# Pass B of an attention block cut into quarter steps, one between every two steps of pass A

## The chip, the cores and the metric

The kernel runs on all 8 cores of one Trainium2 chip. Every core runs the same program on its own share of the batch (2 sequences of 2048 tokens of the 16), with no exchange between cores. The metric is the device time of the slowest core in microseconds. A core has TensorE (PE, matmuls), VectorE (DVE), ScalarE (ACT), GpSimd (POOL) and SyncE (SP, which issues the DMAs). Each works through its own instruction queue, and they meet through semaphores.

## The reference

A "macaron" layer: half a feed-forward block, attention, half a feed-forward block, each on a layer norm and each added to x. Only the attention is touched. Its softmax is computed block by block over the keys, and the running output is divided by the running sum at **every** block (`o_new = (alpha * o + p @ v) / l_new`), which is not the ordinary softmax:

```python
x = x + 0.5 * ffn(layernorm(x), w_gate, w_up, w_down)
x = x + attn(layernorm(x), Wq, Wk, Wv, Wo)
x = x + 0.5 * ffn(layernorm(x), w_gate, w_up, w_down)
...
def step(carry, kv):                      # 32 blocks of 64 keys
    s = einsum('bhnqd,bhkd->bhnqk', qb, kj) * scale
    m_new = maximum(m, s.max(axis=-1))
    p = exp(s - m_new[..., None])
    alpha = exp(m - m_new)
    l_new = alpha * l + p.sum(axis=-1)
    o_new = (alpha[..., None] * o + p @ vj) / l_new[..., None]
```

There are 16 heads of 64 elements, 2048 queries and 2048 keys for each sequence. The feed-forward blocks have ternary weights and 8-bit activations.

## The kernel before

`build_program` writes the instruction queue of every engine by hand: `b.emit` appends an instruction to one engine's queue, `b.wait` appends a wait on a semaphore to it, and each engine runs its queue in that order. `mm_group` emits matmuls into one of eight PSUM banks after waiting until that bank was last read (`bev<bank>`), and ticks `bmm<bank>`; `evac` emits the instruction that reads the bank, after waiting for `bmm<bank>`, and ticks `bev<bank>`. Stages follow one another with barriers: feed-forward, then for each of the two sequences layer norm and projections, `attn_heads`, output projection, then feed-forward again.

`attn_heads` treats a head in two passes.

- **Pass A** (`passA_mm_max` and `passA_sum`) needs 64 steps: 16 query chunks of 128 (`qc`) by 4 key chunks of 512 (`kq`). A step is one matmul into bank 0 or 1 (L964), a maximum over each block of 64 keys on DVE (L973), the running maximum over the blocks so far (L979), its negation on ACT (L985), the exponential of the whole bank with that bias on ACT (L990), and the sums over each block on DVE (L999). The sum of step i is emitted behind the maximum of step i+1.
- **smalls_augT** turns block maxima and sums into one additive correction for each query and block (exponentials and logarithms on ACT, scans on DVE), and writes it with 16 transposes through banks 2 and 3 (L1081) into the second half of `q_aug`. A matmul of `k_aug` and `q_aug` then gives the corrected score at once.
- **Pass B** (`passB_kc`) takes 16 key chunks of 128 (`kc`). Each has four S matmuls of 512 queries into banks 2 and 3 by turns (L1104), four exponentials on ACT into the buffer `ppt` (L1113), and four PV matmuls that add into banks 4 to 7 (L1121). All four PV matmuls stand behind all four exponentials. `passB_tail` copies banks 4 to 7 to `o_fm` on ACT (L1137).

Pass B of head h-1 is woven into pass A of head h. `passA_loop` (L1147) counts pass-A steps in `i`, and after every fourth it emits one whole `passB_kc`; after the loop come `passB_tail` and `smalls_augT`. Head 0 runs pass A alone, and after the last head pass B runs alone (L1173 on). So each sequence has 15 woven heads, and a core 30.

Where each thing stands in the queues matters for the change. In PE's queue a woven group reads: four A matmuls, four S matmuls, four PV matmuls. In ACT's: four times (negation, exponential of A), then four exponentials of B. Since S matmul 2 needs bank 2 back, only two S matmuls can run ahead of the exponentials.

The waits of a step are few: exponential B waits also for the PV matmuls that last read its `ppt` buffer, two `kc` back (semaphore `pv`).

Of the kernel before, what the change touches and what calls it, by code (L numbers as in the profile page):

```python
# [11 lines left out]
AF = mybir.ActivationFunctionType  # L12
# [5 lines left out]
H = 16  # L18
# [103 lines left out]
def build_program():  # L122
    b = Builder()
# [63 lines left out]
    ps = [e(nc.psum_tensor(f"psbank{i}", [128, 512], F32)) for i in range(8)]  # L187
# [3 lines left out]
    bank_ev = [0] * 8  # L191

    def mm_group(matmuls, bank):
        b.wait("tensor", f"bev{bank}", bank_ev[bank])
        for m in matmuls[:-1]:
            b.emit("tensor", m)
        v = b.emit("tensor", matmuls[-1], tick=f"bmm{bank}")
        bank_mm[bank] = v
        return v

    def evac(eng, fn, bank):
        b.wait(eng, f"bmm{bank}", bank_mm[bank])
        v = b.emit(eng, fn, tick=f"bev{bank}")
        bank_ev[bank] = v
        return v
# [718 lines left out]
    def attn_heads(Ba, Bh, sq, tag, vdone):  # L924
        o_fm, v_tm, k_fm, q_fm = Ba.o_fm, Ba.v_tm, Ba.k_fm, Ba.q_fm
        p0a, ppt = Bh.p0a, Bh.ppt
# [13 lines left out]
        def prologue(h):  # L940
            pi = h % 2
            ch = h // 2
            qof = 64 * pi
            ka, qa = k_aug2[pi], q_aug2[pi]
            if h >= 2:
                b.wait("vector", f"{tag}pB", pB_vals[h - 2])
            if h == 0:
                for nm, v in vdone:
                    b.wait("vector", nm, v)
            b.emit("vector", lambda E, ch=ch, qof=qof, ka=ka: E.tensor_copy(  # L950
                ka[qof:qof + 64, :], k_fm[qof:qof + 64, ch, :]))
            b.emit("vector", lambda E, ch=ch, qof=qof, qa=qa: E.tensor_copy(
                qa[qof:qof + 64, :], q_fm[qof:qof + 64, ch, :]),
                tick=f"{tag}aug")
            augv[h] = b.semval(f"{tag}aug")
# [40 lines left out]
        def passA_sum(qc, kq, ev):  # L996
            bk = kq % 2
            b.wait("vector", f"bev{bk}", ev)
            b.emit("vector", lambda E, qc=qc, kq=kq: E.tensor_reduce(  # L999
                sc_E[:, qc, kq * 8:(kq + 1) * 8],  # L1000
                p0a[:, kq * 512:(kq + 1) * 512].rearrange(
                    "p (a x) -> p a x", a=8), AX.X, ALU.add),
                tick=f"{tag}v")

        def smalls_augT(h):
            pi = h % 2
            aof = 64 * (1 - pi)
            qa = q_aug2[pi]
            vA = b.semval(f"{tag}v")
            b.wait("vector", f"{tag}v", vA)  # L1010
            b.emit("vector", lambda E: E.tensor_sub(
# [77 lines left out]
        def passB_pre(h):  # L1089
            b.wait("tensor", f"{tag}aug", augv[h])  # L1090
            if h == 0:
                b.wait("tensor", f"{tag}ind", 32)
            for pvb in (4, 5, 6, 7):
                b.wait("tensor", f"bev{pvb}", bank_ev[pvb])

        def passB_kc(h, kc):
            pi = h % 2
            ch = h // 2
            ka, qa = k_aug2[pi], q_aug2[pi]
            sp = kc % 2  # L1100
            for qq in range(4):
                bk = 2 + qq % 2
                mm_group([
                    (lambda E, kc=kc, qq=qq, bk=bk, ka=ka, qa=qa: E.matmul(  # L1104
                        ps[bk][:], ka[:, kc * 128:(kc + 1) * 128],
                        qa[:, qq * 512:(qq + 1) * 512],
                        start=True, stop=True))], bk)
                if kc >= 2:
                    b.wait("scalar", f"{tag}pv", b.semval(f"{tag}pv") - 1)
                else:  # L1110
                    b.wait("scalar", f"{tag}pv", b.semval(f"{tag}pv"))
                ev = evac("scalar", lambda E, qq=qq, bk=bk, sp=sp:
                          E.activation(  # L1113
                              ppt[sp][:, qq * 512:(qq + 1) * 512],
                              ps[bk][:], AF.Exp), bk)
            b.wait("tensor", f"bev{2}", bank_ev[2])
            b.wait("tensor", f"bev{3}", bank_ev[3])
            for qq in range(4):
                pvb = 4 + qq
                b.emit("tensor", lambda E, kc=kc, qq=qq, sp=sp,  # L1120
                       h=h, pi=pi, pvb=pvb: E.matmul(  # L1121
                           ps[pvb][64 * pi:64 * pi + 64, :],
                           v_tm[:, kc, h * 64:(h + 1) * 64],
                           ppt[sp][:, qq * 512:(qq + 1) * 512],
                           start=(kc == 0), stop=(kc == 15),
                           tile_position=(0, 64 * pi)))
            b.tick_last("tensor", f"{tag}pv")

        def passB_tail(h):
            pi = h % 2  # L1130
            ch = h // 2
            pvv = b.semval(f"{tag}pv")
            for qq in range(4):
                pvb = 4 + qq
                b.wait("scalar", f"{tag}pv", pvv)
                v2 = b.emit("scalar", lambda E, qq=qq, ch=ch, pi=pi,
                            pvb=pvb: E.copy(  # L1137
                                o_fm[64 * pi:64 * pi + 64, ch,
                                     qq * 512:(qq + 1) * 512],
                                ps[pvb][64 * pi:64 * pi + 64, :]),  # L1140
                            tick=f"bev{pvb}")
                bank_ev[pvb] = v2
            b.wait("sync", f"{tag}pv", pvv)
            b.emit("sync", lambda E: E.nop(), tick=f"{tag}pB")
            pB_vals[h] = b.semval(f"{tag}pB")

        def passA_loop(h, hB=None):  # L1147
            pend = None
            i = 0
            for qc in range(16):  # L1150
                for kq in range(4):
                    ev = passA_mm_max(h, qc, kq)
                    if pend is not None:
                        passA_sum(*pend)
                    pend = (qc, kq, ev)
                    if hB is not None and i % 4 == 3:
                        passB_kc(hB, i // 4)
                    i += 1
            passA_sum(*pend)

        for h in range(H):
            prologue(h)
            if h == 0:
                passA_loop(h)
            else:
                passB_pre(h - 1)
                passA_loop(h, hB=h - 1)
                passB_tail(h - 1)
            smalls_augT(h)
        passB_pre(H - 1)  # L1170
        for kc in range(16):
            passB_kc(H - 1, kc)
        passB_tail(H - 1)  # L1173
        heads_done = [(f"bev{i}", bank_ev[i]) for i in (4, 5, 6, 7)]
        return heads_done
# [52 lines left out]
    for sq, tag in ((0, "a0"), (1, "a1")):  # L1228
        ln_scope = mkscope()
        Bl = attn_ln_bufs(ln_scope)  # L1230
        vdone = attn_ln_qkv(Ba, Bl, sq, tag)
        barrier()
        ln_scope.close()
        hd_scope = mkscope()
        Bh = attn_head_bufs(hd_scope)
        hdone = attn_heads(Ba, Bh, sq, tag, vdone)
        barrier()
        hd_scope.close()
        wo_scope = mkscope()
        Bw = attn_wo_bufs(wo_scope)  # L1240
        sta = attn_wo(Ba, Bw, sq, tag, hdone)
        barrier(done=sta)
        wo_scope.close()
# [54 lines left out]
```

How the kernel before makes its waits and increments, by code:

```python
    def emit(self, eng, fn, tick=None, tickn=1):  # L57
        if tick is None:
            self.q[eng].append(fn)
            self.last_tick[eng] = None
            return None
        h = self.sem(tick)
        self.semctr[tick] += tickn
        val = self.semctr[tick]
        self.q[eng].append(lambda E, f=fn, h=h, n=tickn: f(E).then_inc(h, n))
        self.last_tick[eng] = (tick, val)
        return val
# [1 line left out]
    def tick_last(self, eng, name, n=1):  # L69
        if self.last_tick[eng] is not None:
            return self.emit(eng, lambda E: E.nop(), tick=name, tickn=n)
        h = self.sem(name)
        self.semctr[name] += n
        val = self.semctr[name]
        last = self.q[eng][-1]
        assert not isinstance(last, tuple)
        self.q[eng][-1] = (lambda E, f=last, h=h, m=n: f(E).then_inc(h, m))
        self.last_tick[eng] = (name, val)
        return val
# [26 lines left out]
            def body(E):  # L106
                for item in self.q[engname]:
                    if isinstance(item, tuple):
                        _, h, val = item
                        E.wait_ge(h, val)
                    else:
                        item(E)
```

## Time and profile before

| | |
|---|---|
| time before, median of 3 runs | 15763.49 us (15762.86 to 15798.78) |
| the profiled execution's own time | 15831.45 us |
| its span, slowest core (core 4) | 15829.8 us |
| span of the 8 cores | 15704.1 to 15829.8 us |
| mean granted TensorE clock | 0.673 to 0.677 |
| busy share of the span: PE, DVE, ACT | 45%, 43%, 30% |
| the chain that ended last: DVE, PE, issue, ACT, DMA | 33%, 32%, 12%, 11%, 9% |

The profile shows one execution on the slowest core. Busy times are of instructions; a matmul's end is modelled, and neighbouring matmuls overlap in the records, so starts are more reliable than ends. The granted clock is a share of 2.4 GHz: 0.50 is the level of 1.2 GHz, 1.00 that of 2.4, and a value between is a stretch with both. A few matmul records are missing from the trace.

### The profile page before, as it was taken

Reading aid. Unit: us, or ns where it says so; the run is one execution under the profiler, and the core shown is the slowest. Engines: PE = TensorE matmul, PEld = TensorE weight load, DVE = VectorE, ACT = ScalarE, POOL = GpSimd, SP = SyncE. Lnnn points to the kernel's source line nnn. Section 1 sums busy time; section 2 is a strip of 40 time slices with the busy share of each in tenths; the row PEclk is TensorE's granted clock in tenths of the full one; section 3 lists DMA queues with packets and bytes.
Section 4 is the critical chain, followed back from the end, with each engine's and each line's share of the span. In section 5 each row is a group of like instructions: output and inputs, shape, how many; then the busy total and the mean of one; then the engine's idle time right before and its main releaser. Section 6 shows DMA issues by size and latency. Waiting matters only on the chain.

```text
span 15829.8 us, 103417 instructions; the slowest of 8 cores (15704.1 to 15829.8 us)
## 1 busy us (share of the span) xinstructions
PE 7148.1 (45%) x23394; PEld 2573.5 (16%) x23820; DVE 6858.8 (43%) x12428; ACT 4795.3 (30%) x8372; POOL 6.3 (0%) x12
## 2 busy tenths in 40 slices
PE   0000555555536444444444544444444455555555
PEld 0000222222222100001001200010001122222222
DVE  4665333333343444444442254444444333333333
ACT  0111222222213444444443244444444322222222
POOL 0000000000000000000000000000000000000000
PEclk9999777777766555555556655555555577777777
DMA  3110222222210000000001100000000022222222
GB/s 88 61 64 32 75 79 77 78 78 79 78 60 22 0 1 0 0 0 1 0 0 52 35 0 1 0 0 0 1 0 0 19 85 77 78 76 77 77 76 80
DMA packets 431021, 637.01 MB, mean 40 GB/s; under 512 B 49120, under 2 KB 311392, under 8 KB 426336
## 3 DMA queue, kind: packets, MB, share of 16 engines
q1 hardware_dynamic: 426208, 621.97, 12.4%
q0 software_dynamic: 4224, 8.39, 0.4%
q8 instruction: 223, 3.65, 0.1%
q14 instruction: 366, 3.00, 0.1%
HBM read 554.80 MB, written 83.89 MB: 40 GB/s over the span
## 4 chain that ended last, share of the span: by engine, by line
DVE 33%; PE 32%; issue 12%; ACT 11%; DMA 9%; another core or an unknown queue 2%; DVEq 1%; ACTq 0%; SPq 0%; POOLq 0%
PE psbank L594 11%; DVE t L973 9%; PE psbank L1121 6%; DMA t<-wd_q 4%; ACT t L1113 4%; DVE t L999 3%; PE psbank L1104 3%; PE psbank L722 3%; PE psbank L691 2%; DVE t L680 2%; DVE stats L625 2%; PE psbank L896 2%; PE psbank L964 2%; PE psbank L1081 1%
## 5 line engine op out<-in xcount | busy, mean ns | idle before, releaser
L973 DVE TENSOR_REDUCE t<-psbank 128x8 f32<-128x512 f32 x2048 | 1400.9, 684 | 2542.2 <-PE psbank L964 2536.6
L594 PE MATMUL psbank<-t 128*128 128x512 bf16 x8030 | 1799.1, 384 | 37.8 <-ACT t L565 17.5
L964 PE MATMUL psbank<-t 64*128 64x512 bf16 x2048 | 1126.6, 598 | 1485.5 <-ACT t L990 1477.4
L990 ACT ACTIVATE t<-psbank,stats 128x512 f32<-128x512 f32 x2048 | 1407.0, 687 | 312.3 <-ACT stats L985 17.6
L1104 PE MATMUL psbank<-t 128*128 128x512 bf16 x1922 | 1006.9, 594 | 1035.4 <-ACT t L1113 1011.4
L999 DVE TENSOR_REDUCE t<-t 128x8 f32<-128x512 f32 x2048 | 1404.4, 686 | 43.8 <-ACT t L990 35.2
L1113 ACT ACTIVATE t<-psbank 128x512 bf16<-128x512 f32 x2048 | 1106.3, 594 | 229.8 <-PE psbank L1104 196.7
L985 ACT ACTIVATE stats<-t 128x1 f32<-128x1 f32 x2048 | 415.0, 203 | 2479.6 <-DVE t L979 2479.4
L1121 PE MATMUL psbank<-t 128*64 128x512 bf16 x2048 | 945.9, 616 | 432.7 <-ACT t L1113 432.7
L691 PE MATMUL psbank<-idtf,t 128*128 128x128 f32 x2048 | 424.0, 365 | 1504.3 <-DVE t L680 1463.8
L722 PE MATMUL psbank<-t 128*128 128x512 bf16 x4000 | 952.3, 381 | 302.5 <-DMA t<-wd_q 271.3
L611 DVE SCALAR_TENSOR_TENSOR t<-psbank,stats,t 128x512 f32<-128x512 f32 x512 | 384.5, 751 | 1501.5 <-PE psbank L594 1500.5
L594 PEld LDWEIGHTS psbank<-t 128*128 128x128 bf16 x8192 | 806.8, 99 | 1028.7 <-issue 93.4
L561 PE MATMUL psbank<-idtf,t 128*128 128x128 f32 x512 | 124.2, 424 | 1291.9 <-DVE t L552 1291.9
L653 ACT ACTIVATE t<-t,stats 128x4096 f32<-128x4096 f32 x64 | 237.4, 3710 | 1415.0 <-DVE stats L638 1190.3
L1081 PE MATMUL psbank<-idtf,t 128*128 128x128 f32 x512 | 228.3, 446 | 919.5 <-DVE t L1076 919.5
L734 DVE SCALAR_TENSOR_TENSOR t<-psbank,stats,t 128x512 f32<-128x512 f32 x128 | 85.7, 743 | 1243.8 <-PE psbank L722 1243.8
L964 PEld LDWEIGHTS psbank<-t 64*128 64x128 bf16 x2048 | 172.4, 103 | 2569.2 <-issue 2568.2
L691 PEld LDWEIGHTS psbank<-idtf,t 128*128 128x128 f32 x2048 | 316.3, 189 | 1616.1 <-issue 1603.2
L452 ACT ACTIVATE dump<-t 128x1024 f32<-128x1024 f32 x64 | 67.6, 1057 | 1679.7 <-DMA t<-x2d 888.1
L328 PE MATMUL psbank<-stats,ones_c 128*1 128x6 f32 x6 | 0.6, 168 | 1249.2 <-DVE stats L324 1249.2
L722 PEld LDWEIGHTS psbank<-t 128*128 128x128 bf16 x4096 | 369.1, 97 | 881.2 <-issue 515.4
(156 smaller groups left out, 7088.7 us busy)
## 6 DMA issues: line engine op xcount, KB each, us to landing
t<-wg_q SPq DMA_DIRECT2D x128, 1024.0 KB, 5.5
t<-wu_q SPq DMA_DIRECT2D x128, 1024.0 KB, 5.4
t<-wd_q SPq DMA_DIRECT2D x512, 256.0 KB, 2.6
t<-x1d SPq DMA_DIRECT2D x64, 512.0 KB, 3.8
t<-wgT SPq DMA_DIRECT2D x1, 16384.0 KB, 52.3
t<-wuT SPq DMA_DIRECT2D x1, 16384.0 KB, 54.9
t<-wdT SPq DMA_DIRECT2D x1, 16384.0 KB, 54.3
t<-x SPq DMA_DIRECT2D x8, 2048.0 KB, 12.4
```

What stands on the lines that cost most here:

```text
L594: (lambda E, ic=ic, tc=tc, wp=wp, bk=bk: E.matmul(ps[bk][:], xq_fm[:, ic, tc * 128:(tc + 1) * 128], wbuf[:, wp, ic], start=(ic == 0), stop ...
L691: E.transpose(ps[tb][:, j * 128:(j + 1) * 128], gu[:, tc, oc * 128:(oc + 1) * 128], idtf[:]))
L722: E.matmul(ps[bk][:], hq_fm[:, oc, tc * 128:(tc + 1) * 128], wdbuf[:, wp, dc * 512:(dc + 1) * 512], start=(oc == 0), stop=(oc == 31)))
L964: E.matmul(ps[bk][:], q_fm[qof:qof + 64, ch, qc * 128:(qc + 1) * 128], k_fm[qof:qof + 64, ch, kq * 512:(kq + 1) * 512], start=True, stop=True,
L973: E.tensor_reduce(sc_B[:, qc, kq * 8:(kq + 1) * 8], ps[bk][:].rearrange("p (a x) -> p a x", a=8), AX.X, ALU.max))
L985: E.activation(stats[:, nmcol:nmcol + 1], sc_Mq[:, qc, kq:kq + 1], AF.Copy, bias=0.0, scale=-1.0))
L990: E.activation(p0a[:, kq * 512:(kq + 1) * 512], ps[bk][:], AF.Exp, bias=stats[:, nmcol:nmcol + 1], scale=1.0), bk)
L999: b.emit("vector", lambda E, qc=qc, kq=kq: E.tensor_reduce(sc_E[:, qc, kq * 8:(kq + 1) * 8], p0a[:, kq * 512:(kq + 1) * 512].rearrange("p ...
L1081: b.emit("tensor", lambda E, tb=tb: E.transpose(ps[tb][:, 0:128], aughl[:], idtf[:]))
L1104: (lambda E, kc=kc, qq=qq, bk=bk, ka=ka, qa=qa: E.matmul(ps[bk][:], ka[:, kc * 128:(kc + 1) * 128], qa[:, qq * 512:(qq + 1) * 512], start= ...
L1113: E.activation(ppt[sp][:, qq * 512:(qq + 1) * 512], ps[bk][:], AF.Exp), bk)
L1121: h=h, pi=pi, pvb=pvb: E.matmul(ps[pvb][64 * pi:64 * pi + 64, :], v_tm[:, kc, h * 64:(h + 1) * 64], ppt[sp][:, qq * 512:(qq + 1) * 512], s ...
```

## The change

Pass B is issued in quarters. `passB_kc` becomes `passB_sub(h, kc, qq)`: one S matmul, one exponential, a wait of PE for that exponential, and one PV matmul. The loop of pass A emits one such quarter after each of its first 56 steps, instead of a whole `passB_kc` after every fourth of 64. The eight quarters that remain (kc 14 and 15) and `passB_tail` form `passB_rest`, which `smalls_augT` emits first of all through `tail_cb`. The last head's pass B, which runs alone, uses the quarters too. The wait of the exponential for its `ppt` buffer is emitted once for each kc, at its first quarter. The number of matmuls, exponentials and reductions is the same.

```diff
-        def smalls_augT(h):
+        def smalls_augT(h, tail_cb=None):
...
+            if tail_cb is not None:
+                tail_cb()
             vA = b.semval(f"{tag}v")
...
-        def passB_kc(h, kc):
+        def passB_sub(h, kc, qq):
...
-            for qq in range(4):
-                bk = 2 + qq % 2
-                mm_group([ ... S matmul ... ], bk)
+            bk = 2 + qq % 2
+            mm_group([ ... S matmul ... ], bk)
+            if qq == 0:
                 if kc >= 2:
                     b.wait("scalar", f"{tag}pv", b.semval(f"{tag}pv") - 1)
                 else:
                     b.wait("scalar", f"{tag}pv", b.semval(f"{tag}pv"))
-                ev = evac("scalar", ... exponential of one bank ..., bk)
-            b.wait("tensor", f"bev{2}", bank_ev[2])
-            b.wait("tensor", f"bev{3}", bank_ev[3])
-            for qq in range(4):
-                pvb = 4 + qq
-                b.emit("tensor", ... PV matmul qq ...)
-            b.tick_last("tensor", f"{tag}pv")
+            ev = evac("scalar", ... exponential of one bank ..., bk)
+            pvb = 4 + qq
+            b.wait("tensor", f"bev{bk}", ev)
+            b.emit("tensor", ... PV matmul qq ...)
+            if qq == 3:
+                b.tick_last("tensor", f"{tag}pv")
...
-                    if hB is not None and i % 4 == 3:
-                        passB_kc(hB, i // 4)
+                    if hB is not None and i < 56:
+                        passB_sub(hB, i // 4, i % 4)
                     i += 1
             passA_sum(*pend)
+
+        def passB_rest(h):
+            for j in range(56, 64):
+                passB_sub(h, j // 4, j % 4)
+            passB_tail(h)
...
                 passA_loop(h, hB=h - 1)
-                passB_tail(h - 1)
-            smalls_augT(h)
+            smalls_augT(h, tail_cb=(
+                (lambda hh=h - 1: passB_rest(hh)) if h >= 1 else None))
         passB_pre(H - 1)
         for kc in range(16):
-            passB_kc(H - 1, kc)
+            for qq in range(4):
+                passB_sub(H - 1, kc, qq)
         passB_tail(H - 1)
```

## Rows read from the trace of the kernel before

**Rows 1.** Busy time by stretch, the loop of head 1 of the first sequence.

```profile
core 4: us, PE busy (x) PEld busy (x) DVE busy (x) ACT busy (x) POOL busy (x), PEclk, DMA share, GB/s
5137.00:5319.00 182.00, 91.28 (x181) 18.38 (x184) 90.07 (x191) 87.61 (x189) 0.00 (x0) 0.50 0.00 0
```

**Rows 2.** The waits inside the same stretch.

```profile
engine line waited for: us in total, times, longest us
DVE t L973 <- PE psbank L964: 84.7, 16, 5.6
...
PE psbank L1104 <- ACT t L1113: 31.2, 15, 2.5
```

**Rows 3.** Timeline of one group of that loop: start, duration, engine, line, operation.

```profile
5206.56 1.03 PE L964 MATMUL psbank<-t 64*128 64x512 bf16 x2
5207.27 0.69 DVE L973 TENSOR_REDUCE t<-psbank 128x8 f32<-128x512 f32 x1 [5.60 <-PE psbank L964]
5208.07 0.16 DVE L979 TENSOR_REDUCE t<-t 128x1 f32<-128x8 f32 x1
...
5208.32 0.20 ACT L985 ACTIVATE stats<-t 128x1 f32<-128x1 f32 x1 [3.72 <-DVE t L979]
5208.67 0.69 ACT L990 ACTIVATE t<-psbank,stats 128x512 f32<-128x512 f32 x1
...
5211.01 0.58 PE L964 MATMUL psbank<-t 64*128 64x512 bf16 x1 [0.92 <-ACT t L990]
...
5211.52 1.04 PE L1104 MATMUL psbank<-t 128*128 128x512 bf16 x2
...
5211.76 0.68 DVE L973 TENSOR_REDUCE t<-psbank 128x8 f32<-128x512 f32 x1
...
5213.18 0.69 ACT L990 ACTIVATE t<-psbank,stats 128x512 f32<-128x512 f32 x1
5213.76 1.07 ACT L1113 ACTIVATE t<-psbank 128x512 bf16<-128x512 f32 x2
...
5215.18 1.08 ACT L1113 ACTIVATE t<-psbank 128x512 bf16<-128x512 f32 x2 [0.34 <-PE psbank L1104]
5216.37 0.18 PEld L1121 LDWEIGHTS psbank<-t 128*64 128x64 bf16 x2 [1.32 <-issue]
5216.40 1.89 PE L1121 MATMUL psbank<-t 128*64 128x512 bf16 x4 [0.84 <-ACT t L1113]
...
5218.22 1.03 PE L964 MATMUL psbank<-t 64*128 64x512 bf16 x2
```

**Rows 4.** Timeline where that loop ends and `smalls_augT` begins.

```profile
5323.61 2.03 ACT L1137 CAST t<-psbank 64x512 bf16<-64x512 f32 x4 [2.12 <-PE psbank L1121]
5325.53 0.26 ACT L1015 ACTIVATE t<-t 128x64 f32<-128x64 f32 x1
```

**Rows 5.** Timeline of pass B alone, early in one sequence, then in the other.

```profile
8502.39 1.88 PE L1121 MATMUL psbank<-t 128*64 128x512 bf16 x4 [0.84 <-ACT t L1113]
...
8504.20 1.03 PE L1104 MATMUL psbank<-t 128*128 128x512 bf16 x2
8504.91 2.30 ACT L1113 ACTIVATE t<-psbank 128x512 bf16<-128x512 f32 x4 [2.67 <-PE psbank L1104]
...
12552.22 1.01 PE L1104 MATMUL psbank<-t 128*128 128x512 bf16 x2 [0.21 <-issue]
...
12606.57 1.02 PE L1121 MATMUL psbank<-t 128*64 128x512 bf16 x4 [0.84 <-ACT t L1113]
12607.53 0.61 PE L1104 MATMUL psbank<-t 128*128 128x512 bf16 x2
12608.01 2.30 ACT L1113 ACTIVATE t<-psbank 128x512 bf16<-128x512 f32 x4 [1.59 <-PE psbank L1104]
...
12620.08 2.04 ACT L1137 CAST t<-psbank 64x512 bf16<-64x512 f32 x4 [1.99 <-PE psbank L1121]
```

**Rows 6.** Busy time by stretch for pass B alone, columns as in rows 1.

```profile
8494.00:8504.00 10.00, 7.17 (x15) 1.71 (x15) 0.00 (x0) 4.37 (x9) 0.00 (x0) 0.50 0.00 0
...
12552.00:12620.00 68.00, 43.12 (x126) 11.44 (x128) 0.00 (x0) 35.00 (x65) 0.00 (x0) 0.85 0.00 0
```

More of the change, by code:

```diff
@@ L1094, in passB_pre @@
                 b.wait("tensor", f"bev{pvb}", bank_ev[pvb])
-        def passB_kc(h, kc):
+        def passB_sub(h, kc, qq):
             pi = h % 2
-            ch = h // 2
             ka, qa = k_aug2[pi], q_aug2[pi]
             sp = kc % 2
-            for qq in range(4):
-                bk = 2 + qq % 2
[L1103 to L1107, printed above, removed]
+            bk = 2 + qq % 2
+            mm_group([
+                (lambda E, kc=kc, qq=qq, bk=bk, ka=ka, qa=qa: E.matmul(
+                    ps[bk][:], ka[:, kc * 128:(kc + 1) * 128],
+                    qa[:, qq * 512:(qq + 1) * 512],
+                    start=True, stop=True))], bk)
+            if qq == 0:
                 if kc >= 2:
@@ L1111, in passB_kc @@
                     b.wait("scalar", f"{tag}pv", b.semval(f"{tag}pv"))
[L1112 to L1115, printed above, removed]
-            b.wait("tensor", f"bev{2}", bank_ev[2])
-            b.wait("tensor", f"bev{3}", bank_ev[3])
-            for qq in range(4):
-                pvb = 4 + qq
[L1120 to L1126, printed above, removed]
-            b.tick_last("tensor", f"{tag}pv")
+            ev = evac("scalar", lambda E, qq=qq, bk=bk, sp=sp:
+                      E.activation(
+                          ppt[sp][:, qq * 512:(qq + 1) * 512],
+                          ps[bk][:], AF.Exp), bk)
+            pvb = 4 + qq
+            b.wait("tensor", f"bev{bk}", ev)
+            b.emit("tensor", lambda E, kc=kc, qq=qq, sp=sp,
+                   h=h, pi=pi, pvb=pvb: E.matmul(
+                       ps[pvb][64 * pi:64 * pi + 64, :],
+                       v_tm[:, kc, h * 64:(h + 1) * 64],
+                       ppt[sp][:, qq * 512:(qq + 1) * 512],
+                       start=(kc == 0), stop=(kc == 15),
+                       tile_position=(0, 64 * pi)))
+            if qq == 3:
+                b.tick_last("tensor", f"{tag}pv")
         def passB_tail(h):
```

## The prediction

> **What bounds the kernel now.** I read the work by stretches first, then the waits inside the stretch that changes, then its timeline. In a loop of an inner head the granted clock is 0.50, so TensorE runs at 1.2 GHz, and no engine is full: PE, DVE and ACT are each busy about half of 182 us [rows 1]. So order and latency set the pace, not one engine's work. The waits of that stretch show a comb: sixteen times DVE waits 5.3 us on average for a pass-A matmul, and PE waits fifteen times about 2 us for the exponentials of pass B [rows 2]. The timeline shows why [rows 3]. One group is four pass-A steps and then one `passB_kc`, and it takes 5218.22 - 5206.56 = 11.66 us. In the first part the four pass-A steps run as a pipeline: the four maxima start from 5207.27 to 5211.76, one each 4.49 / 3 = 1.50 us, because matmul i+1 is issued while DVE and ACT still work on step i. Then pass B has PE and ACT to itself from 5213.76 on, and DVE idles 5.6 us for the next group.
>
> One more thing is to be read there. The first S matmul of pass B (5211.52) finds its two banks free since the block before, yet it starts only behind the pass-A matmul of 5211.01, which waited for ACT. A ready matmul doesn't pass a waiting one: what stands in PE's queue behind a wait shares that wait.
>
> **The change part by part.** In the new loop PE's queue reads, for each of 56 steps: A matmul i, S matmul i, wait for exponential i of pass B, PV matmul i, A matmul i+1. ACT's reads: negate i, exponential A i, exponential B i. The counts of matmuls, activations and reductions stay. So A matmul i+1 stands behind PV i, that behind exponential B i, that behind exponential A i on ACT, that behind the maximum i on DVE, and that behind A matmul i. Nothing of step i+1 can begin before step i has gone through all engines. The step is the sum of these hops, from start to start, at 1.2 GHz:
> - A matmul to its maximum: 5206.56 to 5207.27, 0.71 us [rows 3].
> - Maximum to second maximum (5208.07): 0.80. To the negation (5208.32): 0.25. To exponential A (5208.67): 0.35 [rows 3].
> - Exponential A to exponential B: 5213.18 to 5213.76, 0.58 [rows 3]. S i has long ended then: it starts one matmul behind A i, some 2 us earlier.
> - Exponential B to PV. The last pair begins at 5215.18 and takes 1.08; one of them takes 0.59, so the second starts at 5215.67, and the PV matmuls at 5216.40: 0.73 [rows 3].
> - PV to the next A matmul: four PV take 5218.22 - 5216.40 = 1.82. A matmul of 512 columns streams in 512 / 1.2 GHz = 0.427, and three are no longer there: 0.54 [rows 3].
>
> Sum: 0.71 + 0.80 + 0.25 + 0.35 + 0.58 + 0.73 + 0.54 = 3.96 us per step, four steps 15.84 where the old group takes 11.66. The sum of pass A's exponentials (`passA_sum`, L999) stays hidden: it runs on DVE behind the second maximum and ends well before the next matmul. For 56 steps: 56 x 3.96 = 221.8 against 14 x 11.66 = 163.2, so +58.6 us per head.
>
> Weight loads are part of these hops. In the trace the load of the first PV starts only after the wait, at 5216.37, 0.03 us ahead of its matmul [rows 3]. The Trainium skill ("TensorE: Matmul & The Clock Gate", section "Architectural detail: the array is 16× 32×32, not 1× 128×128") says that PE's queue may pull weight loads ahead of matmuls in flight. If it did so across the new waits, at most 0.03 us of each of the 1,680 steps would go, about 50 us in all; the row shows no such thing behind a wait, and I count nothing.
>
> The end of each head. Steps 56 to 63 of pass A have no pass B beside them and run as the pipeline does. In the old group exponential B starts 5213.76 - 5206.56 = 7.20 us after the first of four A matmuls; with eight it is 7.20 + 4 x 1.50 = 13.2. The eight remaining `passB_sub` then follow one another with S j+1 behind PV j: S to exponential 0.71 (8504.20 to 8504.91) [rows 5], exponential to PV 0.73, PV to next S 0.54 (8502.39 to 8504.20 is 1.81 for four, the same) [rows 5]: 1.98 each. Seven of these, then 0.73 + 0.54 for the last: 13.2 + 13.9 + 1.3 = 28.4 against 2 x 11.66 = 23.3, so +5.1 per head.
>
> Moving the rest inside `smalls_augT` hides nothing. ACT's queue holds these exponentials and the four output copies ahead of the exponential L1015, which the DVE chain needs right after its first small operation. Today L1015 starts at 5325.53, straight behind the copies that begin at 5323.61 [rows 4], and it will stand in the same place. The only DVE work ahead of it is one small subtraction (L1011). No DMA is issued in this part, and SP's only instruction there is the nop of `passB_tail`, which the prologue two heads later reads.
>
> The last head of each sequence is pass B alone. The old form takes 12620.08 - 12552.22 = 67.9 us to its first copy [rows 5]; it overlaps two exponentials with two S matmuls, and its clock rises to 0.85 on average [rows 6]. The new form is 64 serial sub-steps of 1.98: 126.7 us, +58.8 for each of two sequences. I take this at 1.2 GHz because the early stretch of the old form stands at 0.50 though its matmuls are denser [rows 6]; at 2.4 GHz it would be 64 x 1.54 = 98.6.
>
> Sum: 30 x (58.6 + 5.1) = 1911, plus 2 x 58.8 = 118: +2029 us. On the profiled execution's 15831 that is 17860; that execution lies 68 us above the median of 15763 shown, so on the median I forecast 17790 us, 12.9% slower. Everything outside the heads is untouched.
>
> **Bounds.** The step has no row of its own. From below: PV to A can't be less than the matmul itself, 0.427, so 3.85, which takes off 0.11 x 56 x 30 = 190 us. From above: if a lone matmul must drain before another kind begins, PV to A is its whole 0.63 us, which I read from the four (1.89 less 3 x 0.42) [rows 3], plus 0.03 for the load: 0.66, so 4.08, which adds 200 us. I take the middle value because it was read at the very same change of instruction. The last head's clock takes off at most 56 us. That gives 17540 to 17990.
>
> **The rivals.**
> - *The clock rises (2.4 GHz).* The matmuls come more evenly now. Then A to maximum falls to about 0.48 (12607.53 to 12608.01 for S) and PV to A to 0.96 - 3 x 0.213 = 0.32 (12606.57 to 12607.53) [rows 5]: 3.51 per step, 1.54 per sub-step. Per head 56 x 0.45 + 8 x 0.44 = 28.7 less, 30 heads 861, the last heads 56: 16870 us. Against it: the old loop issues twelve matmuls in 11.66 us and stays at 0.50 throughout [rows 1]; the new one issues twelve in 15.84.
> - *The interleaving works (the other side).* If A matmul i+1 started before PV i's wait ended, the step would fall to ACT's own work, 0.35 + 0.58 + 0.58 = 1.51, about DVE's 1.50. A head would be near 64 x 1.51 = 97 us instead of 187, and 30 heads give back 2700: 13180 us with the last heads' loss. The place is PE's queue between exponential B and PV. It decides from where the step is under (163.2 - 5.1 - 3.9) / 56 = 2.75 us. For it speaks that all engines are half idle; against it the S matmul that didn't pass a waiting A [rows 3]. The Trainium skill ("Perfetto Trace Analysis", section "Optimization Strategy") advises to interleave regimes whose busiest engine differs, which is what the diff does on its face; by that rule alone the time would fall as here, and this trace disagrees as far as the queue is concerned.
> - *Lone matmuls cost more* than the tails of groups: the upper bound above, up to 17990 us, or beyond it if waits after each PV cost 0.1 us more on PE: 18160.
> - *No change:* the lost overlap is paid back elsewhere. I find no cover of 2000 us.
>
> **How the numbers follow.** The serial step at 1.2 GHz 83%, costlier lone matmuls 6%, the raised clock 6%, working interleave 3%, no change 2%. The range 17450 to 18100 holds the first two and leaves out the rest. Faster than -0.3%: 3%; within 0.3% (about 47 us, what can be told here): 1%; slower: 96%.
>
> **What would show it.** Right: per step one L973, one L985, one L990 and one L1113 in strict turn, the next L964 only after L1121; steps of 3.96 us; DVE's idle time before L973 near 1680 x (3.96 - 1.7) = 3.8 ms instead of 2.5; granted clock 0.50 in the loop; PE's wait for L1113 before every L1121. Wrong: an L964 between L1104 and its L1121, a step below 3.7 or above 4.2 us, L1015 starting before the last L1137, or a clock over 0.5 in the loop.

## The result, and the profile after

The changed kernel takes 17831 us (median of 8 runs, 17816 to 17857) where the kernel before took 15789 us (8 runs). The ratio is 1.130, with a 95% interval of 1.128 to 1.131. Forecast were 17790 us, 12.9% slower on the median of 15763 us. The difference of the medians is 2042 us, against 2029 us in the sum.

From the page of the changed kernel, four of the costliest groups, which all belong to the heads. Behind the bar stand busy time and mean duration, then the engine's idle time ahead of the group. The old L1113 is L1114 now and the old L1121 is L1120:

```profile
span 17839.4 us, 103337 instructions; the slowest of 8 cores (17781.8 to 17839.4 us)
...
PE 7580.1 (42%) x23820; PEld 2630.0 (15%) x23820; DVE 6963.8 (39%) x12428; ACT 4778.4 (27%) x8372; POOL 6.3 (0%) x12
...
L1120 PE MATMUL psbank<-t 128*64 128x512 bf16 x2048 | 1240.3, 606 | 4243.7 <-ACT t L1114 4243.7
L973 DVE TENSOR_REDUCE t<-psbank 128x8 f32<-128x512 f32 x2048 | 1412.7, 690 | 4066.6 <-PE psbank L964 4065.5
...
L964 PE MATMUL psbank<-t 64*128 64x512 bf16 x2048 | 1223.5, 601 | 328.0 <-ACT t L990 319.9
L1114 ACT ACTIVATE t<-psbank 128x512 bf16<-128x512 f32 x2048 | 1209.1, 590 | 469.0 <-PE psbank L1104 469.0
```

DVE and ACT do the same work as before (busy 6.86 and 4.80 ms then, 6.96 and 4.78 ms now); PE's busy time is no measure here, since its records of neighbouring matmuls overlap less now. What grew are the waits. PE stands 4.24 ms ahead of the PV matmuls, once for each of the 2048, and DVE 4.07 ms ahead of the maximum of pass A (2.54 before). PE's wait for the A matmul's bank has shrunk from 1.48 to 0.32 ms: it is not the bank that is late, but the instruction ahead of it.

The stretch of [rows 1] after the change (columns as there):

```profile
5137.00:5319.00 182.00, 77.19 (x138) 15.30 (x138) 66.91 (x136) 62.67 (x137) 0.00 (x0) 0.50 0.00 0
```

In the same 182 us the trace has 138 matmuls instead of 181, still at a granted clock of 0.50. One step of the new loop, which answers to [rows 3]:

```profile
5202.33 0.60 PE L964 MATMUL psbank<-t 64*128 64x512 bf16 x1
...
5202.87 0.61 PE L1104 MATMUL psbank<-t 128*128 128x512 bf16 x1
5203.04 0.69 DVE L973 TENSOR_REDUCE t<-psbank 128x8 f32<-128x512 f32 x1 [2.38 <-PE psbank L964]
5203.84 0.17 DVE L979 TENSOR_REDUCE t<-t 128x1 f32<-128x16 f32 x1
5204.10 0.20 ACT L985 ACTIVATE stats<-t 128x1 f32<-128x1 f32 x1 [2.45 <-DVE t L979]
...
5204.45 0.69 ACT L990 ACTIVATE t<-psbank,stats 128x512 f32<-128x512 f32 x1
5205.04 0.59 ACT L1114 ACTIVATE t<-psbank 128x512 bf16<-128x512 f32 x1
5205.74 0.13 PEld L1120 LDWEIGHTS psbank<-t 128*64 128x64 bf16 x1 [2.77 <-issue]
5205.77 0.61 PE L1120 MATMUL psbank<-t 128*64 128x512 bf16 x1 [2.29 <-ACT t L1114]
...
5206.31 0.61 PE L964 MATMUL psbank<-t 64*128 64x512 bf16 x1
```

The reader should follow the starts down the rows: matmul A, maximum, second maximum, negation, exponential A, exponential B, PV, next matmul A. Each begins where the one before lets it, the whole takes 5206.31 - 5202.33 = 3.98 us, and each of the three engines has one long idle stretch of 2.3 to 2.5 us in it. The S matmul (5202.87) is done 1.6 us before its exponential begins: it is early, and that helps nobody. The load of weights for the PV matmul (L1120) stands 0.03 us ahead of its matmul, behind the wait.

The first A matmul of that head, and its end from step 56 to the small operations, which answers to [rows 4]:

```profile
5118.13 0.58 PE L964 MATMUL psbank<-t 64*128 64x512 bf16 x1 [0.31 <-issue]
...
5342.03 1.03 PE L964 MATMUL psbank<-t 64*128 64x512 bf16 x2
...
5355.47 0.59 ACT L1114 ACTIVATE t<-psbank 128x512 bf16<-128x512 f32 x1
5357.45 0.60 ACT L1114 ACTIVATE t<-psbank 128x512 bf16<-128x512 f32 x1 [1.39 <-PE psbank L1104]
...
5370.81 2.03 ACT L1137 CAST t<-psbank 64x512 bf16<-64x512 f32 x4 [0.84 <-PE psbank L1120]
5372.72 0.26 ACT L1017 ACTIVATE t<-t 128x64 f32<-128x64 f32 x1
```

The eight remaining quarters run 1.98 us apart, and L1017 (the old L1015) starts only behind the copies. Pass B alone, in the second sequence (first S matmul, first copy, and the stretch between them), answers to [rows 5] and [rows 6]:

```profile
14503.82 0.58 PE L1104 MATMUL psbank<-t 128*128 128x512 bf16 x1 [0.24 <-issue]
...
14631.10 2.04 ACT L1137 CAST t<-psbank 64x512 bf16<-64x512 f32 x4 [0.84 <-PE psbank L1120]
```

```profile
14503.00:14631.00 128.00, 73.97 (x129) 15.09 (x129) 0.00 (x0) 38.47 (x65) 0.00 (x0) 0.50 0.00 0
```

### The profile page after: what moved, and what is told of

Same layout as the page of the kernel before. It is cut to its first block, busy times and chain, and to the rows that moved or that the text cites. A ratio compares the mean times of both kernels' runs of the same rounds, so it can differ in the third digit from the quotient of the medians.

```text
span 17839.4 us, 103337 instructions; the slowest of 8 cores (17781.8 to 17839.4 us)
## 1 busy us (share of the span) xinstructions
PE 7580.1 (42%) x23820; PEld 2630.0 (15%) x23820; DVE 6963.8 (39%) x12428; ACT 4778.4 (27%) x8372; POOL 6.3 (0%) x12
## 4 chain that ended last, share of the span: by engine, by line
PE 33%; DVE 28%; ACT 15%; issue 14%; DMA 7%; another core or an unknown queue 2%; DVEq 1%; ACTq 1%; SPq 0%
PE psbank L594 10%; DVE t L973 8%; PE psbank L1120 7%; ACT t L1114 7%; PE psbank L964 5%; DMA t<-wd_q 4%; PE psbank L722 3%; ACT stats L985 2%; PE psbank L691 2%; DVE t L979 2%; DVE t L680 2%; DVE stats L625 2%; PE psbank L896 1%; PE psbank L1083 1%
## 5 line engine op out<-in xcount | busy, mean ns | idle before, releaser
L1120 PE MATMUL psbank<-t 128*64 128x512 bf16 x2048 | 1240.3, 606 | 4243.7 <-ACT t L1114 4243.7
L594 PE MATMUL psbank<-t 128*128 128x512 bf16 x8192 | 1831.1, 387 | 25.9 <-ACT t L565 17.2
L964 PE MATMUL psbank<-t 64*128 64x512 bf16 x2048 | 1223.5, 601 | 328.0 <-ACT t L990 319.9
L1114 ACT ACTIVATE t<-psbank 128x512 bf16<-128x512 f32 x2048 | 1209.1, 590 | 469.0 <-PE psbank L1104 469.0
L1104 PE MATMUL psbank<-t 128*128 128x512 bf16 x2048 | 1247.1, 609 | 0.4 <-issue 0.4
L722 PE MATMUL psbank<-t 128*128 128x512 bf16 x4096 | 956.4, 380 | 279.5 <-DMA t<-wd_q 256.1
L1120 PEld LDWEIGHTS psbank<-t 128*64 128x64 bf16 x2048 | 260.8, 127 | 5221.3 <-issue 5221.3
```

The source lines that it names most:

```text
L594: (lambda E, ic=ic, tc=tc, wp=wp, bk=bk: E.matmul(ps[bk][:], xq_fm[:, ic, tc * 128:(tc + 1) * 128], wbuf[:, wp, ic], start=(ic == 0), stop ...
L722: E.matmul(ps[bk][:], hq_fm[:, oc, tc * 128:(tc + 1) * 128], wdbuf[:, wp, dc * 512:(dc + 1) * 512], start=(oc == 0), stop=(oc == 31)))
L964: E.matmul(ps[bk][:], q_fm[qof:qof + 64, ch, qc * 128:(qc + 1) * 128], k_fm[qof:qof + 64, ch, kq * 512:(kq + 1) * 512], start=True, stop=True,
L1104: (lambda E, kc=kc, qq=qq, bk=bk, ka=ka, qa=qa: E.matmul(ps[bk][:], ka[:, kc * 128:(kc + 1) * 128], qa[:, qq * 512:(qq + 1) * 512], start= ...
L1114: E.activation(ppt[sp][:, qq * 512:(qq + 1) * 512], ps[bk][:], AF.Exp), bk)
L1120: h=h, pi=pi, pvb=pvb: E.matmul(ps[pvb][64 * pi:64 * pi + 64, :], v_tm[:, kc, h * 64:(h + 1) * 64], ppt[sp][:, qq * 512:(qq + 1) * 512], s ...
```

## The experiments

Each ran 4 or 5 times beside the kernel before, in three sessions on three chips. The median of the kernel before was 15767 us in the first (e1, e2, e3, e5), 15775 us in the second (e4, e6, e7, e8) and 15795 us in the third (e9, e10). The changed kernel was measured in none of these, so a difference against its 17831 us is uncertain by some tens of us; where that matters, the traces decide.

### e1_defer: the PV matmul one quarter later in PE's queue

```diff
-            b.wait("tensor", f"bev{bk}", ev)
-            b.emit("tensor", ... PV matmul ...)
-            if qq == 3:
-                b.tick_last("tensor", f"{tag}pv")
+            pv_pend.append((h, kc, qq, bk, ev))
+            if len(pv_pend) > 1:
+                pv_one(*pv_pend.pop(0))   # the same wait, PV matmul and tick
```

`passB_tail` first empties `pv_pend`, and the exponential of quarter 0 waits for the `pv` value of the moment, which is again the chunk two back.

> As the changed kernel, but each PV matmul is emitted one quarter later in PE's queue, behind the next A and S matmul; everything else stays, so the lone matmuls and the waits are as many. Serial-chain theory: the queue is now A i+1, S i+1, wait for exponential B i, PV i, A i+2, so the same chain of 3.98 us spans two steps: 1.99 us per step. Per head 56 x 1.99 + 8 x about 1.0 = 119 us less, 30 heads and both last heads: about 14150 us. Rival (the price lies in waits and lone matmuls on PE, not in what stands behind the wait): near the changed kernel, 17600 to 17850 us.

Measured: 14107 us, 0.895 of before (0.893 to 0.896), forecast 14150. The timeline of PE in the loop:

```profile
5150.73 0.60 PE L964 MATMUL psbank<-t 64*128 64x512 bf16 x1
5151.27 0.61 PE L1106 MATMUL psbank<-t 128*128 128x512 bf16 x1
5152.48 0.60 PE L1126 MATMUL psbank<-t 128*64 128x512 bf16 x1 [0.60 <-ACT t L1113]
5153.01 0.60 PE L964 MATMUL psbank<-t 64*128 64x512 bf16 x1
5153.55 0.61 PE L1106 MATMUL psbank<-t 128*128 128x512 bf16 x1
5154.17 0.60 PE L1126 MATMUL psbank<-t 128*64 128x512 bf16 x1
5154.71 0.60 PE L964 MATMUL psbank<-t 64*128 64x512 bf16 x1
```

From 5150.73 to 5154.71 are 3.98 us, and two steps lie in them. The same chain is now shared by two steps. Waits and lone matmuls are as many as in the changed kernel, so the rival that puts the price on them falls. The granted clock in this loop is 0.50 as in the changed kernel, so it has no part in the gain.

### e2_grouped: the quarters together, after every fourth step

```diff
-                    if hB is not None and i < 56:
-                        passB_sub(hB, i // 4, i % 4)
+                    if hB is not None and i < 56 and i % 4 == 3:
+                        for qq in range(4):
+                            passB_sub(hB, i // 4, qq)
```

> As the changed kernel, but the four quarters of a kc are emitted together after every fourth pass-A step (kc 0 to 13), as the old kernel places them. Chain theory: a group takes 7.20 us to the first exponential of B, then three serial quarters of 1.985, then 0.73 + 0.54: 14.4 instead of 4 x 3.98 = 15.9; 14 x 1.5 = 21 us less per head, about 17200 us. Rival (only placing a wait between every two pass-A steps costs): back to the old kernel's group of 11.66, about 15950 us with the last heads' loss.

Measured: 17196 us, 1.090 (1.089 to 1.092), forecast 17200. So of the loss of the changed kernel about 630 us come from weaving the quarters between the steps of pass A. The larger part, 1429 us over the kernel before, is there without the weaving (118 of it in the last heads). It comes from the wait between each exponential and its PV matmul, which makes the four quarters of a group serial:

```profile
5215.00 0.59 ACT L1114 ACTIVATE t<-psbank 128x512 bf16<-128x512 f32 x1
5215.74 0.60 PE L1120 MATMUL psbank<-t 128*64 128x512 bf16 x1 [2.36 <-ACT t L1114]
5216.27 0.61 PE L1104 MATMUL psbank<-t 128*128 128x512 bf16 x1
5216.98 0.60 ACT L1114 ACTIVATE t<-psbank 128x512 bf16<-128x512 f32 x1 [1.39 <-PE psbank L1104]
```

Here ACT idles 1.39 us for each S matmul, where the old group gave it the next bank after 0.34 [rows 3].

### e3_b_first: exponential B ahead of exponential A on ACT

```diff
-                    ev = passA_mm_max(h, qc, kq)     # matmul, maxima, negation, exponential A
+                    vv = passA_mm_max(h, qc, kq)     # matmul and maxima only
                     ...
                     if hB is not None and i < 56:
                         passB_sub(hB, i // 4, i % 4)
+                    ev = passA_act(qc, kq, vv)       # negation, exponential A
```

> As the changed kernel, but in ACT's queue the exponential of pass B stands ahead of the negation and exponential of pass A of the same step; PE's queue, with its wait ahead of each PV, is unchanged. Chain theory: PV i now waits only for A matmul (0.54), S to exponential (0.71), exponential to PV (0.73), and PV to A (0.54): 2.52 us per step; 56 x 1.46 x 30 = 2450 us less, about 15380 us, below the old kernel. Rival (waits and lone matmuls on PE are the price): no gain, 17700 to 17850 us.

Measured: 15354 us, 0.974 (0.972 to 0.975), forecast 15380. PE's queue is that of the changed kernel instruction by instruction, with every wait. Only what stands ahead of the awaited exponential on ACT has changed, and 2477 us are gone:

```profile
5199.60 0.60 PE L964 MATMUL psbank<-t 64*128 64x512 bf16 x1
...
5200.14 0.61 PE L1108 MATMUL psbank<-t 128*128 128x512 bf16 x1
...
5200.84 0.60 ACT L1118 ACTIVATE t<-psbank 128x512 bf16<-128x512 f32 x1 [0.96 <-PE psbank L1108]
...
5201.58 0.60 PE L1124 MATMUL psbank<-t 128*64 128x512 bf16 x1 [0.84 <-ACT t L1118]
...
5202.12 0.60 PE L964 MATMUL psbank<-t 64*128 64x512 bf16 x1
```

The chain is 0.54 + 0.70 + 0.74 + 0.54 = 2.52 us. Pass A's maxima and exponentials run beside it.

### e5_last_old and e6_all64: the two smaller terms

```diff
 # e5_last_old
-            for qq in range(4):
-                passB_sub(H - 1, kc, qq)
+            passB_kc(H - 1, kc)
 # e6_all64
-                    if hB is not None and i < 56:
+                    if hB is not None:
...
-            for j in range(56, 64):
-                passB_sub(h, j // 4, j % 4)
```

> As the changed kernel, but the last head of each sequence uses the old passB_kc. Term of the sum: 2 x (126.7 - 67.9) = 118 us less, about 17715 us. If the clock already rises there in the changed kernel, only some 60 us less, 17770 us.

Measured: 17721 us, 1.124 (1.122 to 1.125): 110 us less than the changed kernel in the other session. The two intervals together leave some 35 us either way, so the 118 us of the term are not told safely from the 60 of the other reading by the times; the traces do it. From first S matmul to first copy the last heads take 127.5 and 127.3 us in the changed kernel, at a clock of 0.50, and 68.9 and 67.2 in e5: 119 us less for both.

> As the changed kernel, but all 64 quarters in the loop and only the copies of passB_tail at the start of smalls_augT. By the terms of the sum 64 x 3.98 = 254.7 us stand against 56 x 3.98 + 28.4 = 251.3: 3.4 us more per head, about 17930 us. If the rest were hidden in smalls_augT by other work, all of its 15 us would come back here: 18100 or more.

Measured: 17969 us, 1.139 (1.136 to 1.141): 138 us more, where 103 were forecast, while the second reading of that text (270 or more) isn't met. In the traces the heads follow one another 292.0 us apart against 288.4, so 3.6 us more for each, where the forecast had 3.4; the rest of the 138 lies outside the heads. The quarters cost nearly the same in the loop as ahead of the small operations, so nothing in `smalls_augT` hides them.

### e4_defer_bfirst, e7_defer2, e8_defer2_bfirst: how far the chain can be taken away

All have the 64 quarters in the loop. e4 joins the edits of e1 and e3; e7 is e1 with `len(pv_pend) > 2`; e8 is e7 with the edit of e3.

> Both cures of e1 and e3 together, and all 64 quarters in the loop: PV one quarter later on PE, exponential B ahead of exponential A on ACT. Chain theory: the chain is 2.52 us over two steps, 1.26, which is below every engine's own work: PE's three lone matmuls took 1.61 us from start to start in the run with PV deferred, ACT about 1.52, DVE 1.50. So the step is 1.5 to 1.6 us and now set by work; 64 x 1.6 + 3 = 105 us per head against 135 in that run: about 13230 us (13000 at 1.5). If a cost in waits of its own remained, it would stay above 13500.

> PV two quarters later on PE, exponential A first on ACT as in the changed kernel, all 64 quarters in the loop. Chain theory: 3.98 us over three steps, 1.33, below the engines' work: the same 1.5 to 1.6 us step, 13000 to 13300 us. If only the order of the exponentials mattered beyond the first deferral, it would stay at the 1.99 us step of e1, near 14100.

> Both: PV two quarters later and exponential B first, all 64 in the loop. Chain theory: with the step already set by the engines' work, nothing more is to be had: within 0.5% of the better of the two other runs of this call, about 13200 us.

Measured: 13310 us (0.843, interval 0.841 to 0.846), 13333 us (0.845, 0.843 to 0.848) and 13309 us (0.843, 0.841 to 0.845). Three different ways of shortening the chain per step end within 0.2% of one another, as they should if it no longer sets the step. All three miss their forecasts a little, 13310 against 13230, 13333 against 13300 at most, 13309 against 13200: the step had been put at 1.6 us at most and is 1.65 in each, which makes 64 x 0.05 x 30 = 96 us. They also differ from e1 in having all 64 quarters in the loop, and no run has that change alone with the deferral; but the shorter step, 2.00 to 1.65, makes 64 x 0.35 x 30 = 670 of the 800 us between e1 and e4. The loop of e4, busy time in a stretch, and PE's timeline:

```profile
5140.00:5160.00 20.00, 20.00 (x38) 4.13 (x37) 17.90 (x38) 17.04 (x37) 0.00 (x0) 0.50 0.00 1
```

```profile
5159.87 0.61 PE L964 MATMUL psbank<-t 64*128 64x512 bf16 x1
5160.41 0.61 PE L1110 MATMUL psbank<-t 128*128 128x512 bf16 x1
5160.95 0.64 PE L1130 MATMUL psbank<-t 128*64 128x512 bf16 x1
5161.52 0.61 PE L964 MATMUL psbank<-t 64*128 64x512 bf16 x1
```

PE's records fill the stretch, while DVE is busy 90% and ACT 85%. A record is a little longer (0.61) than the distance of the starts (0.54 to 0.57), so full records alone prove little. But of the 169 matmuls in steps 5 to 61 of head 1, one waits in e4 and none in e7. So PE now sets the step, at 1.2 GHz.

### e9_pairs and e10_best_again: are the changes of kind the last limit?

```diff
-                    if hB is not None:
-                        passB_sub(hB, i // 4, i % 4)
+                    if hB is not None and i % 2 == 1:
+                        for j in (i - 1, i):
+                            passB_sub(hB, j // 4, j % 4)   # S matmuls and exponentials
+                        while len(pv_pend) > 2:
+                            pv_one(*pv_pend.pop(0))        # then the PV matmuls
```

Against e7, `passB_sub` itself then emits PV matmuls only in the last head.

> As e7 (PV two quarters later), but pass B is emitted two quarters at a time after every second pass-A step, so that PE sees A, A, S, S, PV, PV instead of A, S, PV. In e7 PE's records fill the loop wholly and start 0.54 us apart, where a stream of one kind has 0.43: theory, each change of the kind costs 0.11 us and now sets the step of 1.63. With half the changes PE needs 3 x 0.427 + 1.5 x 0.11 = 1.45 and DVE's 1.50 sets the step: 64 x 0.13 x 30 = 250 us less than e7, about 13080 us. Rival: the paired order makes an A matmul wait for its bank, and the four banks of A and S are too few: same as e7 or slower, 13330 to 13700 us.

> The kernel of e4 once more, on the same chip as e9, for the ratio of the two: 13310 us, and 0.843 of the kernel before.

Measured: e9 13520 us (0.856, 0.855 to 0.857), e4's kernel again 13316 us (0.842, 0.840 to 0.844). The 13080 us forecast for e9 are missed by 440, in the range of its rival (13330 to 13700), and its trace shows that rival:

```profile
5161.60 0.61 PE L964 MATMUL psbank<-t 64*128 64x512 bf16 x1
...
5162.77 0.58 PE L964 MATMUL psbank<-t 64*128 64x512 bf16 x1 [0.56 <-ACT t L990]
...
5163.28 1.04 PE L1106 MATMUL psbank<-t 128*128 128x512 bf16 x2
...
5164.26 1.06 PE L1126 MATMUL psbank<-t 128*64 128x512 bf16 x2
5165.25 0.60 PE L964 MATMUL psbank<-t 64*128 64x512 bf16 x1
```

Two matmuls of one kind start 0.43 us apart (1.04 less one of 0.61), and a change of kind adds about 0.11. That it is the kind, and not the new weights that come with it, rows at a clock of 1.00 show. The first is of the feed-forward in the kernel before, where each matmul has weights of its own; the others are S and PV by turns in the last head of e7:

```profile
3001.09 1.89 PE L722 MATMUL psbank<-t 128*128 128x512 bf16 x8 [0.59 <-DMA t<-wd_q]
```

```profile
10080.38 0.39 PE L1106 MATMUL psbank<-t 128*128 128x512 bf16 x1
10080.70 0.40 PE L1126 MATMUL psbank<-t 128*64 128x512 bf16 x1
10081.03 0.39 PE L1106 MATMUL psbank<-t 128*128 128x512 bf16 x1
```

Eight of one kind take 1.89 us, so they start (1.89 - 0.39) / 7 = 0.21 us apart; by turns it is 0.32 to 0.33. So this part of e9's theory holds. But in its loop the second A matmul now waits 0.56 us for its bank, with all of pass B queued behind it. Whether a loop with fewer changes of kind and no such wait would be faster stays open.

## Why the prediction was right

- **The order of PE's queue.** That a matmul ready to run doesn't pass one that waits was read from a single row of before [rows 3]. The step of the changed kernel, e1 and e3 all rest on it: the step came out to 1%, the times of e1 and e3 to 0.3%.
- **The step of 3.96 us.** The step shown measures 3.98: 0.71, 0.80, 0.26, 0.35, 0.59, 0.73, 0.54 against 0.71, 0.80, 0.25, 0.35, 0.58, 0.73, 0.54. Hops from start to start, read in the old order, held in the new one. The 56 steps of the head shown took 5342.03 less 5118.13 (its first A matmul), 223.9 us, 4.00 each, against 221.8.
- **The end of a head.** Forecast 28.4 us from the A matmul of step 56; the first copy begins at 5370.81, 28.8 us after it. The A-only steps ran 1.49 to 1.50 us apart, the sub-steps 1.98.
- **Pass B alone.** 14503.82 to 14631.10 in one sequence is 127.3 us, against 126.7. The clock stayed at 0.50 in the changed kernel, where the old form rose to 0.85 [rows 6]. That choice stood on thin ground, one stretch of 10 us at the start of the old form, which rose to the higher level later on; that it came out is in part luck. The traces of e5 and of the changed kernel give 119 us for the term of 118.
- **The small operations hide nothing.** L1017 starts 1.9 us behind the first copy, as L1015 did [rows 4], and e6 bears it out.
- **Off in size.** DVE's idle time was put at 3.8 ms and is 4.07: its own work in a step is 1.55 us (0.69 + 0.17 + 0.69), not the 1.7 that I took off. The forecast of the time didn't use that number. The woven heads follow one another 288.4 us apart in both sequences of the changed kernel, against 223.9 and 223.6 before (A matmul to A matmul, 14 distances each). That is 64.5 and 64.8 us for each head where the sum had 63.7, or 1939 for the 30; with 118 for the last heads it makes 2057 us, inside the interval of the measured 2042 (2026 to 2073).
- **The rivals.** The raised clock: 0.50 in the loop, not met. Costlier lone matmuls: PV to A is 0.54, as from the group, so not met. The working interleave: not in this order. Its figure, 13180 us, was nearly reached by e4 and e8 (13309), which do what it asks for: the next A matmul no longer waits behind the exponential of its own step. That the figures are so near is in part luck: the step is 1.65 us and not 1.51, which costs 270 us, and the last heads take 52 us instead of the 127 in that sum, which gives back 150. So the advice to interleave regimes, from the Trainium skill ("Perfetto Trace Analysis", section "Optimization Strategy"), comes true by 15.7% once the awaited instruction is emitted behind the work it would block; with the wait inside the step it cost 13%. The Trainium skill ("TensorE: Matmul & The Clock Gate", section "Architectural detail: the array is 16× 32×32, not 1× 128×128") also says that PE's queue can pull weight loads ahead of matmuls in flight. Across the new waits the trace doesn't show it: in none of the 2048 PV matmuls of the changed kernel does the load start more than 0.03 us ahead of its matmul.

## What to carry to other kernels

In a queue that runs in order, a wait between a producer on another engine and its consumer stops everything behind it. Before weaving two pieces of work, write down each engine's queue and follow the starts from one step to the same point of the next: here the loop took the longest such round trip divided by the number of steps that it spans, as long as no engine was full. Finer pieces alone make the round trips more frequent; emitting the consumer one piece later lets more steps share them, putting the awaited work first on its own engine shortens them, and each can be sized from hops of the old trace before it is built. Stop when an engine's records fill the loop: further deferral gave nothing here.

## What was not expected of the hardware

In e4, e7 and e8 PE's records fill the loop (20.00 of 20.00 us in the row of e4), and the granted clock is still 0.50. The old pass B alone had PE busy 23.65 of 38.00 us late in its stretch, and the clock stood at 0.91 there. In the last head of e7, pass B alone too (second row below), PE was busy 29.87 of 30.00 us and the clock stood at 1.00:

```profile
8525.00:8563.00 38.00, 23.65 (x74) 6.49 (x76) 0.00 (x0) 19.54 (x36) 0.00 (x0) 0.91 0.00 1
```

```profile
10075.00:10105.00 30.00, 29.87 (x92) 9.17 (x91) 0.00 (x0) 27.08 (x46) 0.00 (x0) 1.00 0.00 1
```

That kinds alternate singly is not by itself what keeps the clock low: in the last head of e7 S and PV alternate singly too (10080.38 and the rows behind it), and they run at 2.4 GHz. What the loop has beside them is pass A, its matmul L964 and its work on DVE and ACT. Why the clock stays low there was not tested and is open. It caps this order. An estimate: three starts 0.33 us apart, as in that last head, would make a step of PE 1.0 us, and DVE and ACT, busy 90% and 85% of the loop already, would be the next limit.
